# A sum over keys with its operands exchanged: exponentials stationary, keys moving, seven slots at once

## The chip, the cores and the metric

The kernel runs on the 8 cores of one Trainium2 chip, one program on every core with its own data. The metric is the device time of the slowest core in microseconds (us): the median of 3 runs of the kernel before is 216.98 us (216.65 to 234.3).

## The reference, cut to what matters

A layer of gated slot attention with a mixture of experts behind it, in fp32. T = 1024 rows, width 256, 16 heads of 128, M = 64 slots a head:

```python
q, k, v = heads(hs @ Wq.T), heads(hs @ Wk.T), heads(hs @ Wv.T)   # q and k then rotated
es  = exp(clip(hs @ Ws1.T @ Ws2.T + bs2));  enz = 1 / cumsum(es, rows)
A   = where(mask, q @ k.T * scale, 0)
ok  = enz * (A @ es)                       # A @ es over all earlier rows
qv  = softmax(ok, slots)
W2  = where(mask, (qv * enz) @ es.T, 0);   o = W2 @ v
x   = x + (norm(o) * silu(g)) @ Wo.T
x   = x + two-of-seven experts and a shared one (layernorm(x))
```

For the rows of other chunks `A @ es` is `q @ (k.T @ es)`: a sum `k.T @ es` over those rows, 128 x 64 for each head. That sum is what the change touches.

## The kernel before, in words

Each core owns 128 rows (slot 0) and holds up to seven chunks of earlier rows (slots 1 to 7; for chunks that do not come before the core's own the exponentials are 0). The 16 heads go in four groups of 4 (`g`), each with eight steps, one for each slot: `n = 8 g + s`, 32 steps in all. In step n the program does:

- TensorE: `keys(n)`, 6 float32r matmuls of 512 columns (L444); the late stages of the group before (`MIDDLE`); `slot_logits` (L459); `add_state(n - 1)`; the early stages of this group (`END`).
- DVE: `rotate_keys`, two products out of PSUM (L744, L745); `clip` (L757) and its share of the stages.
- POOL: `add_keys`, the sum of the two products (L1236); `add_slots`, the low half of the exponentials (L1245) and their running sum `acc` (L1253).
- ACT: `slot_exp` (L1037, L1038), and copies out of PSUM.

`add_state` (L463 on) has two halves. **The key sum** (L470): for each of 4 heads one fp32 matmul, the keys of the slot (128 x 128) stationary and the exponentials (64 columns) moving, into `S_bank`, 128 x 64 a head. **The value sum** (L480): 6 float32r matmuls into `E_bank`. After slot 7 DVE scales `S_bank` into `S` (L772); the matmuls `ok` (L568) read it. "ok open" (L562) comes ahead of them and does the core's own rows.

Every engine works its list in the order written; semaphores join them. The lists come from the tables `MIDDLE`, `END`, `LAST` and `TAIL`: an entry `("ok", 1)` at place s is the stage `ok` of the group before, in step s. `TAIL` is what is left after step 31, with the gate and output stages of the last groups (`LEFT`). Stages take three PSUM banks in turn, so a stage waits until the one three places earlier in the list has been read (`bank_before`). The stages in the order of their data: `cum` (a running sum of exponentials, then `enz` on DVE), `values_sum` (L544), `ok`, a softmax (DVE, ACT, DVE: L813 to L857), `p` (a turn, L493), `w2` (L577), `o open` and `o` (L583, L590), `og` on DVE (L840), its square sums on ACT (L1110), `og_back` (turn), `wo` and `wo more` (L601), and the addition into `xs` on DVE (L849). `projection_hi` and `projection_lo` split the weights of `v` and `gate` (ACT L1023, DVE L751); `sums_hi` and `sums_lo` split `acc` for `cum` (ACT L1049, DVE L766).

`values_sum` already has the form that the change brings to the key sum: the exponentials' side (`ET`, 64 columns of a head) is stationary, the weights of 128 columns move, and even heads write to PSUM partitions 0 to 63, odd ones to 64 to 127:

```python
last = pe.matmul(bk[M * (h % 2):M * (h % 2) + M, h // 2 * DH:(h // 2 + 1) * DH],
          ET[:, kt, h * M:(h + 1) * M], wv[g % 2][:, kt, h * DH:(h + 1) * DH],
```

## Time and profile before

| what | value |
|---|---|
| median of 3 runs | 216.98 us |
| the profiled execution, first to last instruction of its slowest core | 213.9 us |
| PE, DVE, POOL, ACT busy share of it | 93%, 66%, 51%, 38% |
| share of PE in the chain that ended last | 73% |
| key sum on PE (L470) | 28.6 us busy, 224 records |
| `values_sum` on PE (L544) | 4.6 us busy, 64 records |

The profile is of one execution; the time of that execution by the outer clock is not shown, so its span is set beside the median, which is 3.1 us longer. An fp32 matmul leaves two records (two weight loads, two passes), a float32r one leaves one. A busy time merges records that overlap, so what one record costs is read from the chain, where a run of records stands with the time that it held the engine. Step 8 begins with L444 at 55.33 us, step 9 at 61.88, step 17 at 100.23, step 25 at 138.57; the experts' part begins near 185.

### The profile page before, as it was taken

What the parts mean: (1) busy time and instruction counts of PE and PEld (TensorE: products, weight loads), DVE (VectorE), ACT (ScalarE), POOL (GpSimd) and SP (SyncE); (2) the same over time, 40 slices, a digit from 0 to 9 for tenths busy, and PEclk for the clock granted to TensorE, in tenths of its full rate; (3) what the DMA queues carried; (4) which work ended last, traced back from release to release, by engine and by line L of the source; (5) the groups of instructions that cost most, each with busy time, mean ns of one, the idle gap of its engine ahead of it and who ended that gap; (6) DMA issues with size and microseconds to landing.
All of it is one profiled execution on the core that took longest, in us unless ns stands there. A gap on an engine that the chain in (4) does not pass through costs nothing.

```text
span 213.9 us, 3662 instructions; the slowest of 8 cores (210.8 to 213.9 us)
## 1 busy us (share of the span) xinstructions
PE 198.3 (93%) x1315; PEld 174.4 (82%) x1315; DVE 141.6 (66%) x268; ACT 80.6 (38%) x199; POOL 109.5 (51%) x130
## 2 busy tenths in 40 slices
PE   7469599979999999999999999999999899899994
PEld 7457359868988998899899889989987777789983
DVE  1353976494988875688887568978748865642335
ACT  2152036634133367403344741315263044038440
POOL 2161754969636877932688794267779401200000
PEclk9969958999999999999999999999999999999999
DMA  5999843002019300150770006000000009920000
GB/s 106 224 321 307 312 164 100 0 27 74 0 9 297 141 0 3 41 155 6 121 319 0 3 2 193 5 0 0 5 0 0 2 15 302 324 102 0 0 0 25
DMA packets 5329, 19.80 MB, mean 93 GB/s; under 512 B 600, under 2 KB 1120, under 8 KB 5312
## 3 DMA queue, kind: packets, MB, share of 16 engines
q1 hardware_dynamic: 5312, 19.58, 29.7%
q8 instruction: 10, 0.16, 0.3%
q14 instruction: 7, 0.06, 0.1%
HBM read 19.44 MB, written 0.13 MB: 91 GB/s over the span
## 4 chain that ended last, share of the span: by engine, by line
PE 73%; DVE 9%; DMA 5%; issue 4%; SPq 3%; POOL 3%; ACT 2%; POOLq 0%; DVEq 0%; ACTq 0%
PE bank L444 17%; PE bank L470 10%; PE bank L480 9%; PE bank L651 7%; DMA w_in<-slot_w 5%; PE bank L534 3%; PE bank L676 3%; PE bank L502 3%; PE bank L493 2%; PE bank L459 2%; PE bank L601 2%; PE bank L590 2%; PE bank L577 2%; PE bank L583 2%; PE bank L568 2%
## 5 line engine op out<-in xcount | busy, mean ns | idle before, releaser
L444 PE MATMUL bank<-wk,hT 128*128 128x512 f32 x192 | 52.8, 411 | 0.0
L1236 POOL TENSOR_TENSOR k<-rk,rk 128x512 f32<-128x512 f32 x28 | 36.2, 1293 | 9.9 <-DVE rk L745 9.9
L444 PEld LDWEIGHTS bank<-wk,hT 128*128 128x128 f32 x192 | 35.0, 192 | 7.5 <-issue 1.0
L744 DVE TENSOR_TENSOR rk<-bank,turns_s 128x512 f32<-128x512 f32 x32 | 22.0, 687 | 22.1 <-PE bank L444 21.9
L470 PE MATMUL bank<-es,k 128*128 128x64 f32 x224 | 28.6, 270 | 0.4 <-POOL k L1236 0.3
L470 PEld LDWEIGHTS bank<-es,k 128*128 128x128 f32 x224 | 27.6, 193 | 1.3 <-ACT es L1038 0.7
L1245 POOL TENSOR_TENSOR es<-es,es 128x256 fp32r<-128x256 f32 x28 | 22.8, 814 | 10.2 <-ACT es L1038 10.0
L1037 ACT ACTIVATE es<-sclip,consts_s 128x256 fp32r<-128x256 f32 x28 | 14.3, 510 | 34.7 <-DVE sclip L757 19.3
L480 PE MATMUL bank<-es,h 128*128 128x256 f32 x168 | 26.6, 294 | 0.0
L745 DVE TENSOR_TENSOR rk<-bank,turns_s 128x512 f32<-128x512 f32 x32 | 21.7, 680 | 0.0
L480 PEld LDWEIGHTS bank<-es,h 128*128 128x128 f32 x168 | 21.7, 189 | 0.0
L1253 POOL TENSOR_TENSOR acc<-acc,es 128x256 f32<-128x256 f32 x24 | 18.9, 786 | 0.0
L459 PE MATMUL bank<-w,s 96*128 96x256 f32 x32 | 11.6, 362 | 4.1 <-DVE s L731 2.4
L1038 ACT ACTIVATE es<-sclip,consts_s 128x256 f32<-128x256 f32 x28 | 13.9, 497 | 0.0
L757 DVE TENSOR_SCALAR sclip<-bank 128x256 f32<-128x256 f32 x32 | 13.3, 415 | 0.1
L1260 POOL TENSOR_TENSOR qT<-rq 128x512 f32<-128x512 f32 x4 | 5.1, 1271 | 14.2 <-DVE rq L794 14.2
L459 PEld LDWEIGHTS bank<-w,s 96*128 96x128 f32 x32 | 6.3, 197 | 6.9 <-DVE sclip L757 3.8
L607 PE MATMUL bank<-ones 128*128 128x128 f32 x58 | 9.0, 323 | 1.1 <-POOL neghalf L1278 1.1
L1236 POOL TENSOR_TENSOR k_own<-rk,rk 128x512 f32<-128x512 f32 x4 | 5.1, 1276 | 9.3 <-DVE rk L745 9.3
L607 PEld LDWEIGHTS bank<-ones 128*128 128x128 f32 x58 | 8.7, 236 | 1.1 <-POOL neghalf L1278 1.1
L534 PE MATMUL bank<-vg,hT 128*128 128x512 f32 x36 | 9.4, 397 | 0.0
L849 DVE SCALAR_TENSOR_TENSOR xs<-bank,rstd,xs 128x256 f32<-128x256 f32 x16 | 7.7, 483 | 1.7 <-PE bank L601 1.0
(169 smaller groups left out, 352.2 us busy)
## 6 DMA issues: line engine op xcount, KB each, us to landing
wm_b<-wmoe SPq DMA_DIRECT2D x5, 768.0 KB, 11.1
wm_a<-wmoe SPq DMA_DIRECT2D x3, 768.0 KB, 9.5
wk_raw<-wk_in SPq DMA_DIRECT2D x4, 512.0 KB, 6.8
wv<-wv_in SPq DMA_DIRECT2D x4, 512.0 KB, 9.8
wq<-wq_in SPq DMA_DIRECT2D x4, 512.0 KB, 8.2
wg<-wg_in SPq DMA_DIRECT2D x4, 512.0 KB, 4.1
wo<-wo_in SPq DMA_DIRECT2D x4, 512.0 KB, 7.8
turns_s<-turns SPq DMA_DIRECT2D x2, 384.0 KB, 12.5
```

The lines of the kernel that those rows point to most:

```text
L444: last = pe.matmul(k_bank[n % 2][:], hT[:, a, kt, s * P:(s + 1) * P], wk[g % 2][:, b, kt, :], start=(a + b + kt == 0), stop=(b == 1 and kt ...
L459: pe.matmul(sl_bank[:, 0:GM], s96[:, s * P:(s + 1) * P], w96[:, g * GM:(g + 1) * GM], start=True, stop=True).then_inc(sl_full, 1)
L470: last = pe.matmul(S_bank[:, h * M:(h + 1) * M], k[n % 2][:, h * DH:(h + 1) * DH], es[n % 2][:, h * M:(h + 1) * M], start=(s == 1 and h == ...
L480: last = pe.matmul(E_bank[:, kt * GM:(kt + 1) * GM], h2[:, a, s - 1, kt * P:(kt + 1) * P], es2[n % 2][:, b], start=(s == 1 and kt + a + b ...
L534: last = pe.matmul(bk[:], hT[:, a, kt, 0:P], vg2[:, b, kt, :], start=(a + b + kt == 0), stop=(b == 1 and kt == KT - 1))
L607: pe.matmul(stage_banks[1][:, 0:P], ones[:], ones[:], start=True, stop=True)
L651: last = pe.matmul(dst[:, (i * KT + mt) * P:(i * KT + mt + 1) * P], matrix(2 * j + i, w)[:, kt, mt * P:(mt + 1) * P], rhs(i, kt), start=(k ...
L744: dve.tensor_tensor(rk[n % 2][0][:].rearrange("p (h s d) -> p h s d", h=G, s=2), src, cs, ALU.mult)
L745: dve.tensor_tensor(rk[n % 2][1][:].rearrange("p (h s d) -> p h s d", h=G, s=2), src[:, :, ::-1, :], sn, ALU.mult).then_inc(k_read, 1)
L1236: pool.tensor_tensor(dst[:], rk[n % 2][0][:], rk[n % 2][1][:], ALU.add).then_inc(k_ready, 1)
L1245: pool.tensor_tensor(es2[n % 2][:, 1], es[n % 2][:], es2[n % 2][:, 0].bitcast(F32), ALU.subtract).then_inc(es_lo, 1)
L1253: pool.tensor_tensor(acc[g % 2][:], acc[g % 2][:], es[n % 2][:], ALU.add).then_inc(acc_ready, 1)
```

## The change

The key sum gets its operands exchanged: for each head the exponentials (64 columns) are stationary and the keys (128 columns) move. The result is the transposed sum, 64 x 128, even heads in partitions 0 to 63 of `S_bank`, odd ones in 64 to 127. It isn't done slot by slot any more: the keys and exponentials of all seven slots of a group are kept (`k` has 8 buffers, `es` 7), and all 28 matmuls run in one go in the first step of the next group, behind the last value sum. In the last group slots 1 to 6 run in step 31 and slot 7 behind it. DVE scales the result into `St`; a new stage `S_turn` turns it with two transposes, and ACT copies it into `S`. The value sum stays slot by slot. The tables are reordered: `ok`, `p` and `o` come a step later, `values_sum` ahead of `q`, and `TAIL` is rewritten. POOL adds the keys in place, into the buffer that DVE wrote the first product to. Some tiles move to other addresses.

```diff
-        MIDDLE = ((("cum", 1),), (("ok open", 1), ("ok", 1)), (), (("w2", 1), ("o open", 1)),
-                  (("o", 1),), (("og_back", 1),), (), (("wo", 1), ("wo more", 1)))
-        END = ((("q", 0), ("values_sum", 1)), (("k_turn", 0),), (("p", 1), ("a", 0)), (("es_turn", 0),), (("v", 0),), (),
+        MIDDLE = ((("cum", 1),), (("S_turn", 1), ("ok open", 1)), (("ok", 1),), (), (("w2", 1), ("o open", 1)),
+                  (("o", 1),), (("og_back", 1),), (("wo", 1), ("wo more", 1)))
+        END = ((("values_sum", 1), ("q", 0)), (("k_turn", 0),), (("a", 0),), (("p", 1), ("es_turn", 0)), (("v", 0),), (),
...
-        TAIL = (("ok", 0), ("gate", 0), ("values_sum", 0), ("p", 0), ("og_back", 1), ("w2", 0), ("o open", 0), ("o", 0),
-                ("wo", 1), ("og_back", 0), ("wo more", 1), ("wo", 0), ("wo more", 0))
+        TAIL = (("S_turn", 0), ("gate", 0), ("ok", 0), ("values_sum", 0), ("og_back", 1), ("wo", 1), ("p", 0),
+                ("wo more", 1), ("w2", 0), ("o open", 0), ("o", 0), ("og_back", 0), ("wo", 0), ("wo more", 0))
...
+            def add_keys_state(g, slots):
+                if g > 0 and slots[0] == 1:
+                    pe.wait_ge(St_ready, g)
+                for s in slots:
+                    pe.wait_ge(es_ready, g * NC + s + 1)
+                    pe.wait_ge(k_ready, g * NC + s + 1)
+                    for h in range(G):
+                        at_m = M * (h % 2)
+                        last = pe.matmul(S_bank[at_m:at_m + M, h // 2 * DH:(h // 2 + 1) * DH],
+                                         es[s - 1][:, h * M:(h + 1) * M], k[s][:, h * DH:(h + 1) * DH],
+                                         start=(s == 1 and h < 2), stop=(s == PRE and h >= 2), skip_group_check=True)
+                if slots[-1] == PRE:
+                    last.then_inc(S_done, 1)
...
-                for h in range(G):
-                    last = pe.matmul(S_bank[:, h * M:(h + 1) * M], k[n % 2][:, h * DH:(h + 1) * DH],
-                                     es[n % 2][:, h * M:(h + 1) * M],
...
+                elif name == "S_turn":
+                    pe.wait_ge(St_ready, g + 1)
+                    turn(bk, St, NPAIR).then_inc(S_turned, 1)
...
+                if n == STEPS - 1:
+                    add_keys_state(NG - 1, range(1, PRE))
                 if n > 0 and (n - 1) % NC > 0:
                     add_state(n - 1)
+                if n > 0 and n % NC == 0:
+                    add_keys_state(n // NC - 1, range(1, NC))
...
+            add_keys_state(NG - 1, range(PRE, NC))
             add_state(STEPS - 1)
...
-                dve.tensor_scalar(S[:], S_bank[:, 0:GM], SCALE, None, ALU.mult).then_inc(S_ready, 1)
+                dve.tensor_scalar(St[:], S_bank[:, 0:NPAIR * DH], SCALE, None, ALU.mult).then_inc(St_ready, 1)
...
+                elif name == "S_turn":
+                    act.wait_ge(S_turned, g + 1)
+                    if g > 0:
+                        act.wait_ge(ok_full, g)
+                    act.activation(S[:], bk[:, 0:GM], ACT.Copy).then_inc(S_ready, 1)
...
+                    if g > 0:
+                        act.wait_ge(S_done, g)
+                        act.wait_ge(acc_ready, g * PRE)
+                    dst = es[s - 1]
...
-                pool.tensor_tensor(dst[:], rk[n % 2][0][:], rk[n % 2][1][:], ALU.add).then_inc(k_ready, 1)
+                pool.tensor_tensor(k[s][:], k[s][:], rk[n % 2][:], ALU.add).then_inc(k_ready, 1)
```

How the change moves the work, first on PE in steps 8 and 9 (names are the line, the operation and output<-inputs; in the kernel before the key sum is L470, in the changed one L476). Before:

```order
L556 MATMUL bank<-acc,ones_r 128x256 x2
L459 MATMUL bank<-w,s 128x256
L470 MATMUL bank<-es,k 128x64 x4
L480 MATMUL bank<-es_1,h 128x256 x6
L502 MATMUL bank<-hTo,wq 128x128 x8
L544 MATMUL bank<-wv,ET 64x128 x8
L444 MATMUL bank<-wk,hT 128x512 x6
L562 MATMUL bank<-es_own,aT 128x64 x4
L568 MATMUL bank<-S,qT 128x64 x4
```

and in the changed kernel:

```order
L572 MATMUL bank<-acc,ones_r 128x256 x2
L465 MATMUL bank<-w,s 128x256
L493 MATMUL bank<-es_1,h 128x256 x6
L476 MATMUL bank<-k,es 64x128 x28
L560 MATMUL bank<-wv,ET 64x128 x8
L515 MATMUL bank<-hTo,wq 128x128 x8
L450 MATMUL bank<-wk,hT 128x512 x6
L506 MATMUL bank<-first_s,St 128x128 x2
L578 MATMUL bank<-es_own,aT 128x64 x4
```

The 28 key matmuls stand together ahead of `values_sum`, which has their form, and `ok` (L584 there) has gone to step 10.

Second, PE from the running sum of the last group to the last turn of `p`, in the kernel before:

```order
L556 MATMUL bank<-acc,ones_r 128x256 x2
L562 MATMUL bank<-es_own,aT 128x64 x4
L470 MATMUL bank<-es,k 128x64 x4
L480 MATMUL bank<-es_1,h 128x256 x6
L568 MATMUL bank<-S,qT 128x64 x4
L534 MATMUL bank<-vg,hT 128x512 x6
L544 MATMUL bank<-wv,ET 64x128 x8
L493 MATMUL bank<-first_s,pnz 128x128 x2
```

and in the changed one:

```order
L572 MATMUL bank<-acc,ones_r 128x256 x2
L578 MATMUL bank<-es_own,aT 128x64 x4
L476 MATMUL bank<-k,es 64x128 x4
L493 MATMUL bank<-es_1,h 128x256 x6
L506 MATMUL bank<-first_s,St 128x128 x2
L550 MATMUL bank<-vg,hT 128x512 x6
L584 MATMUL bank<-S,qT 128x64 x4
L560 MATMUL bank<-wv,ET 64x128 x8
L506 MATMUL bank<-first_s,og 128x128 x4
L617 MATMUL bank<-wo,ogT_first 128x256 x2
L506 MATMUL bank<-first_s,pnz 128x128 x2
```

`ok` has moved behind the gate (L550), and `p` behind the turn and first output matmuls of the group before.

Third, DVE in the sixth step of a group, where the low half of the gate's weights is made; in the changed kernel:

```order
L770 TENSOR_TENSOR k<-bank,turns_s 128x512
L771 TENSOR_TENSOR rk<-bank,turns_s 128x512
L866 TENSOR_TENSOR og<-bank,sg 128x512
L783 TENSOR_SCALAR sclip<-bank 128x256
L777 TENSOR_TENSOR vg<-wg,vg 128x1024
```

Before, `og` stood one step earlier, so that here the two products and the clip came straight ahead of the split.

## Rows read from the trace of the kernel before

**Rows 1.** Cores: span, mean granted TensorE clock.
```profile
core 6: 213.9 us, clock 0.976
```

**Rows 2.** The page: the chain that ended last, by engine.
```profile
PE 73%; DVE 9%; DMA 5%; issue 4%; SPq 3%; POOL 3%; ACT 2%; POOLq 0%; DVEq 0%; ACTq 0%
```

**Rows 3.** Windows: length, busy of PE, PEld, DVE, ACT, POOL, granted clock, DMA share, GB/s.
```profile
31.20:60.00 28.80, 27.40 (x185) 24.87 (x184) 20.63 (x34) 13.83 (x28) 21.72 (x22) 0.96 0.12 38
61.88:100.23 38.35, 38.34 (x269) 34.64 (x267) 29.36 (x49) 15.58 (x37) 25.19 (x28) 1.00 0.29 90
100.23:138.57 38.34, 38.33 (x268) 34.62 (x266) 29.34 (x49) 15.58 (x37) 25.16 (x28) 1.00 0.31 90
138.57:172.44 33.87, 32.74 (x227) 29.57 (x226) 24.13 (x37) 12.04 (x31) 23.22 (x26) 1.00 0.00 1
```

**Rows 4.** The chain of waits at a group's end and behind: start, us held, what.
```profile
57.49 0.84 PE bank L470 x8
58.33 0.76 PE bank L480 x6
59.09 1.78 PE bank L502 x16
60.88 1.07 PE bank L544 x16
...
76.94 0.89 PE bank L590 x8
...
103.80 0.44 PE bank L493 x4
```

**Rows 5.** Weight loads by line: names, shapes, count, busy us, mean ns.
```profile
L470 PEld LDWEIGHTS bank<-es,k 128*128 128x128 f32 x224 | 27.6, 193 | 1.3 <-ACT es L1038 0.7 <-issue 0.4
L544 PEld LDWEIGHTS bank<-wv,ET 128*64 128x64 f32 x64 | 3.6, 136 | 0.7 <-issue 0.4
```

**Rows 6.** The chain in group 0, the features' matmuls and what followed.
```profile
38.38 1.40 PE bank L427 x6
...
46.51 0.42 DVE sclip L757
```

**Rows 7.** POOL's timeline, end of group 0: start, us, instruction, idle before it.
```profile
48.19 1.29 POOL L1236 TENSOR_TENSOR k<-rk,rk 128x512 f32<-128x512 f32 x1 [1.02 <-DVE rk L745]
...
54.14 0.75 POOL L1253 TENSOR_TENSOR acc<-acc,es 128x256 f32<-128x256 f32 x1
```

**Rows 8.** DVE's timeline, a split in step 4 and steps 5 to 7 of group 2.
```profile
112.45 1.50 DVE L751 TENSOR_TENSOR vg<-wv,vg 128x1024 fp32r<-128x1024 f32 x1
...
120.73 0.69 DVE L744 TENSOR_TENSOR rk<-bank,turns_s 128x512 f32<-128x512 f32 x1 [2.21 <-PE bank L444]
...
122.27 2.21 DVE L751 TENSOR_TENSOR vg<-wg,vg 128x1024 fp32r<-128x1024 f32 x1
...
128.01 0.69 DVE L803 SCALAR_TENSOR_TENSOR sg<-sg,bank 128x512 f32<-128x512 f32 x1 [2.01 <-ACT sg L1080]
...
132.70 0.42 DVE L766 TENSOR_TENSOR acc<-acc 128x256 fp32r<-128x256 f32 x1
```

**Rows 9.** PE's timeline: `cum` in step 24, the turn of `p` in the last group.
```profile
133.66 0.40 PE L556 MATMUL bank<-acc,ones_r 128*128 128x256 f32 x2
...
174.86 0.44 PE L493 MATMUL bank<-first_s,pnz 128*128 128x128 f32 x2
```

**Rows 10.** The chain of waits in the last group and behind it.
```profile
158.34 0.72 PE bank L444 x3
...
166.11 0.70 POOL acc L1253
...
168.55 0.50 PE bank L556 x2
...
172.44 0.43 DVE okz L813
...
173.36 0.44 DVE okd L817
...
180.99 0.59 ACT ogT_last L1118
```

**Rows 11.** ACT's timeline in the last group: the copy of V.
```profile
174.97 0.38 ACT L1090 ACTIVATE V<-bank 128x256 f32<-128x256 f32 x1 [0.25 <-PE bank L544]
```

More of the change, by code:

```diff
@@ L110, in build @@
         hTo = sb(ctx, "hTo", [P, KT, P])
-        ws1_s = sb(ctx, "ws1_s", [P, 2, KT, P], F32R)
-        w96_in = sb(ctx, "w96_in", [96, H * M + 1])
+        opening = ExitStack()
+        ws1_s = sb(opening, "ws1_s", [P, 2, KT, P], F32R)
+        w96_in = sb(opening, "w96_in", [96, H * M + 1])
+        opening.close()
+        V = sb(ctx, "V", [P, NPAIR * DH])
+        pnz = sb(ctx, "pnz", [P, GM])
+        enz = sb(ctx, "enz", [P, GM])
+        okz = sb(ctx, "okz", [P, GM])
+        okd = sb(ctx, "okd", [P, GM])
+        pexp = sb(ctx, "pexp", [P, GM])
+        past_opening = sb(ctx, "past_opening", [P, 8])
         w96_raw, one_s = w96_in[:, 0:H * M], w96_in[:, H * M:H * M + 1]
@@ L133, in build @@
         wo = [sb(ctx, f"wo{i}", [P, G, D]) for i in range(2)]
[L136 to L138 removed]
+        ffn = ExitStack()
+        hn2 = sb(ffn, "hn2", [P, D])
+        h2T = sb(ffn, "h2T", [P, KT, P])
+        prT = sb(ffn, "prT", [NE, P])
+        ffn.close()
+        rk = [sb(ctx, f"rk{i}", [P, GW]) for i in range(2)]
+        k = [sb(ctx, f"k{i}", [P, GW]) for i in range(NC)]
         sclip = [sb(ctx, f"sclip{i}", [P, GM]) for i in range(2)]
[L140 removed]
+        es = [sb(ctx, f"es{i}", [P, GM]) for i in range(PRE)]
         es2 = [sb(ctx, f"es2_{i}", [P, 2, GM], F32R) for i in range(2)]
@@ L158, in build @@
         esT = sb(ctx, "esT", [P, NPAIR, P])
-        enz = sb(ctx, "enz", [P, GM])
-        okz = sb(ctx, "okz", [P, GM])
         okmax = sb(ctx, "okmax", [P, G])
-        okd = sb(ctx, "okd", [P, GM])
-        pexp = sb(ctx, "pexp", [P, GM])
-        pnz = sb(ctx, "pnz", [P, GM])
         psum_row = sb(ctx, "psum_row", [P, G])
@@ L273, in build @@
         run = list(OPENING) + [x for n in range(STEPS) for x in at(MIDDLE, n) + at(END, n)] + list(TAIL)
-        read_out = {"cum": (enz_ready, 1), "values_sum": (V_ready, 1), "ok open": (okz_ready, 1), "p": (pT_ready, 2),
+        read_out = {"cum": (enz_ready, 1), "S_turn": (S_ready, 1), "values_sum": (V_ready, 1), "ok open": (okz_ready, 1), "p": (pT_ready, 2),
                     "w2": (w2T_ready, 1), "o open": (ssq_ready, 1), "og_back": (ogT_ready, 1), "wo": (wo_added, 4, 2),
@@ L740, in rotate_keys @@
                     dve.wait_ge(k_ready, n - 1)
+                if n >= NC:
+                    if s == 0:
+                        dve.wait_ge(kt_full, n // NC)
+                    else:
+                        dve.wait_ge(S_done, n // NC)
                 src = k_bank[n % 2][:].rearrange("p (h s d) -> p h s d", h=G, s=2)
```

44 lines of the change are left out of this document (12 added, 32 removed).

## The prediction

> **What bounds the kernel now.** I read the cores first: the slowest spans 213.9 us at a mean granted clock of 0.976 [rows 1]. All durations below come from this one execution. The median, 216.98 us, lies 3.1 us above that span; I take this distance as fixed and set the change of the span against the median.
>
> The chain of waits puts 73% on PE [rows 2]. Since busy shares are averages over stages, I then cut the span at the group starts [rows 3]. From step 9 to 17, and again to 25, PE is busy in 38.34 of 38.35 us at a granted clock of 1.00 (2.4 GHz), while DVE has 29.4 and POOL 25.2. Work taken off PE there shortens a group, until DVE or POOL is late. Group 0 (31.2 to 60) and the last group (138.57 to 172.44) are another matter: PE has about 1.1 to 1.4 us of holes in each, and the chain leaves PE. In group 0 it goes through DVE for 7 us behind the features' matmuls [rows 6], in the last group through POOL and `acc` into `cum` [rows 10].
>
> **What a key sum costs in either form.** The chain shows one slot's key sum (8 records) holding PE for 0.84 us: 105 ns a record [rows 4]. Only 64 columns move in it, but each record has its own 128-column weight load. The form of the change is that of `values_sum`: 64 stationary columns, 128 moving, halves of the partitions in turn. Its 16 records hold PE for 1.07 us, 67 ns each [rows 4], and its weight loads last 136 ns on average against 193 [rows 5]. Of those 1.07 us a part is paid once, where the form begins; the 28 matmuls stand directly ahead of `values_sum`, which pays that part already. From the nearest rows, a record of the 56 costs between 50 ns (16 x 50 = 0.8 us, leaving 0.27 for the entry) and 67 ns; I take 55, near the lower end, since the entry is not paid again. `q` (L502), with full weight loads and the same 128 moving columns, takes 1.78/16 = 111 ns [rows 4]: that is the price if the two halves do not run beside each other, and the upper bound.
>
> **The sum, by place.**
>
> 1. *Work on PE in a group.* Removed: 7 x 0.84 = 5.9 us. Added: 56 x 0.055 = 3.1 us, and two transposes at 0.44/4 each, 0.2 us [rows 4]. Net 2.6 us less. The scaling by DVE and the copy by ACT lie beside `values_sum`, `q` and the next keys (over 4 us of PE work).
>
> 2. *Group 0: no gain, +0.2 us.* Six key sums leave steps 2 to 7, but `cum` in step 8 waits for `acc`, and POOL works without a pause from 48.19 to 54.89 towards it [rows 7]. This row of 6.7 us keeps its length. It began with keys that waited for DVE, and DVE's chain started at the features' matmuls, 38.38 [rows 6]. Ahead of those stand two key sums, 1.7 us; most of this arrives. So `cum` comes 1.5 to 2.1 us earlier (the latter if DVE's low halves, then beside POOL's, go undisturbed); I take 2.0. Step 8 loses its own 0.84 and gains 3.1: +0.2 us at the start of step 9, between -0.1 and +0.8.
>
> 3. *Groups 1 and 2: -1.7 us each, -3.4.* PE alone would give -2.6. DVE gives part back. `og` now stands ahead of the split of the gate's weights in step 5, and PE loses three key sums in steps 5 to 7. On PE, from the end of the keys of step 5 (DVE's 120.73) to the second half of `cum` (133.66) [rows 8, 9] are 12.9 us; less 3 x 0.84, plus `o` at 0.89 [rows 4], makes 11.3. On DVE: products 1.2, `og` 0.6, clip 0.35, split 2.21, products and clip 1.5 [rows 8], then ACT's two exponentials 0.9 and `tanh` 0.6, which it does in this order, then from `sg` to the end of `acc`'s low half 5.1 (128.01 to 133.12) [rows 8]: 12.5 us. PE waits 1.2. A split may take 1.50 instead of 2.21 [rows 8], then 0.5. I take 0.9.
>
> 4. *Last group to `cum`: -5.5 us.* Step 25 starts 3.2 us earlier. Up to the end of the keys of step 29 (159.05 before [rows 10]) another three key sums and `o` go, and S_turn comes: -3.2 again, so 152.65. From there the chain before took 10.0 us (159.05 to 169.05) over products, POOL's keys and `acc` twice, ACT's and DVE's halves of it [rows 10]. `o` has moved into this step: its `og` (0.6), then its `rstd` on POOL (den and pow, 1.2, of which before nothing stood here) lengthen it by some 0.9, as ACT's squares partly lie beside POOL's keys. `cum` ends at 163.55, 5.5 us earlier. The six key sums put in step 31 (2.7 us) lie in the time that PE waits for `acc`.
>
> 5. *From `cum` to okz: +1.8.* Before 3.4 us (169.05 to 172.44) [rows 10]. Now in line on PE: ok open 0.84, slot 7's keys 0.5 and a change of form 0.2, value sum 0.76, S_turn 0.22, gate 1.4, ok 0.89, then on DVE `sg` with half its time ahead of okz: 5.2. The new turn and ACT's copy into `S` lie beside the gate.
>
> 6. *From okz to the turn of `p`: +1.5.* Before 2.4 us (172.44 to 174.86) [rows 9, 10]. Now okz to the end of okd 1.36 [rows 10], pexp 0.45, then ACT's copies of V, 0.38 [rows 11], and of the turned `og`, 0.7 (0.59 in the chain for the last one, [rows 10]), the first half of `wo` 0.86, then `p`: 3.9. Behind `p` the order is about as long as before: two additions on DVE come ahead of its copy, but an output stage that stood behind `o` is gone. I count 0.
>
> Sum: -5.5 + 1.8 + 1.5 = -2.2 us, at 211.7 us of span, or **214.8 us** beside the median. The experts' weights start to load when the gate of the last group is done, which is 6 us earlier, so no DMA is late.
>
> **The rivals.** A measurement of this kernel tells about 2% (4.3 us) from no change.
>
> *A. The losses of terms 3 and 6 do not come.* PE's rows are dense and most waits that I set up hang on 0.5 us. Without the stall in groups 1 and 2 (-1.8) and with `p` no later than before (-1.5) the sum is -5.5: 211.5 us. If in addition group 0 and the last one were PE's alone, all four groups would give 2.6: 206.6, which rows 7 and 10 speak against. Chance 0.24 for A, of which 0.04 beyond 210.
>
> *B. The gain is given back entirely.* Group 0 at its upper bound (+0.6), a full stall of 1.2 twice (+0.6), a record at 60 ns (+0.9): -0.1 us, 216.9. With DVE's two additions ahead of the copy of `p` counted in part (+0.6), 217.5. Chance 0.16. That the change does nothing on PE at all is excluded by the moved rows: 28 matmuls stand in one place.
>
> *C. The two halves do not overlap: slower.* The place is the 56 records of step 8, 16 and 24. In `values_sum` four records for one half of the partitions follow each other, here two, with two waits on semaphores between slots. If each record then costs what one of `q` does, 111 ns, a batch takes 6.2 us in place of 3.1: +3.1 in each of three groups and, as PE's pause before `cum` takes a part, +1.6 in the last one: 10.9 us over the forecast, 225.7 us. It decides from 88 ns a record: there the sum reaches +4.3 us (33/56 x 10.9 = 6.4 over the forecast). Against it speaks 67 ns with the entry [rows 4] at the same shapes. Chance 0.08. The Trainium skill ("TensorE: Matmul & The Clock Gate", Part 3) says that a weight load overlaps matmuls in flight only when its row group differs; all loads of the batch use all rows, so by that rule the 56 would queue and the time would be this rival's. The trace of `values_sum`, whose loads use all rows too, does not agree: 136 ns a load and yet 67 ns a record.
>
> **How the numbers follow.** The forecast, with its terms at either bound, holds from 212.7 to 216.5: chance 0.50. A has 0.24, B 0.16, C 0.08, and 0.02 is for anything else. The predicted time is the forecast's, 214.8. The range goes from 210.8 (into A) to 217.8 (over B); outside are C and the far end of A, and some tenth more. Faster by over 2% means below 212.6: nearly all of A, 0.23. Slower by over 2% means above 221.3: C and a little, 0.09. Within: 0.68.
>
> **What the profile after would show.** The key sum's line with 224 records and about 13 us of PE in the chain in place of 23.5; each batch about 3.1 us long. Step 9 at 62.1 (before 61.88), step 17 near 98.7, step 25 near 135.4. A wait of PE for DVE's `acc` of some 0.9 us ahead of the second half of `cum` in steps 16 and 24; none means A. In the last group `cum` ending near 163.5, okz near 168.7 and `p` near 172.6. Batches of 5 us or more mean C. The prediction is wrong if batches are fast and the group starts still do not move, or if the first step of the experts moves by more than 5 us.

## The result and the profile after

The changed kernel took 227.6 us in the median of its first four executions, 221.65 us in the profiled one; the ratio to the kernel before is 1.0244 [1.0169, 1.0319]. In two of these four executions two cores of one die ran at a lower clock and took over 10 us more, and the ratios here and below leave such executions out. Five further executions gave a median of 221.87 us and a ratio of 1.024 [1.0174, 1.0306]. The kernel has become slower by 2.4%, and by 1.7% at the least, where 214.8 us (210.8 to 217.8), a gain of 1%, had been forecast. The cores of the profiled execution, span and mean granted clock (before: [rows 1]):

```profile
core 5: 212.9 us, clock 0.992
...
core 7: 218.2 us, clock 0.977
```

The chain by engine is the second thing to see. PE had 73% of it [rows 2]:

```profile
PE 45%; DVE 20%; issue 10%; POOL 9%; ACT 6%; DMA 5%; SPq 3%; POOLq 0%; DVEq 0%; ACTq 0%
```

The kernel has gone from one that PE bounds to one that PE, DVE, ACT and POOL bound in turn. The windows between the starts of steps 9, 17, 25 and okz on core 7 (length, busy of PE, PEld, DVE, ACT, POOL, granted clock, DMA share, GB/s) answer to [rows 3]:

```profile
63.12:100.68 37.56, 35.56 (x272) 31.50 (x270) 28.92 (x48) 15.73 (x38) 25.26 (x28) 1.00 0.28 92
100.68:138.22 37.54, 35.56 (x272) 31.53 (x270) 28.90 (x48) 15.74 (x38) 25.24 (x28) 1.00 0.28 93
138.22:172.91 34.69, 31.80 (x237) 27.58 (x235) 25.34 (x40) 12.91 (x33) 22.46 (x26) 1.00 0.00 0
```

PE's work in a long group fell by 2.8 us (38.34 to 35.56), as forecast (2.6), but the group only by 0.8: PE now waits 2.0 us in it. The last row, from step 25 to okz, has 34.69 us where it had 33.87.

To see where the time went I measured the same points on every core: the keys of step 2 (a point shortly behind the loading), the starts of steps 9, 17, 25 and 29, DVE's reciprocal (the end of `cum`), okz, the last `og`, and the first statistics of the second layer norm. "Fall" is a drop of the granted clock from 1.00 to 0.50 (from 2.4 to 1.2 GHz) for some microseconds. Three windows of core 7 show it, with the columns as above: ahead of the batch in step 8, behind the pause there, and in the last output stage:

```profile
50.50:54.30 3.80, 2.02 (x10) 1.23 (x8) 2.73 (x6) 0.81 (x2) 3.52 (x4) 1.00 0.00 0
54.90:58.00 3.10, 3.10 (x25) 2.88 (x25) 2.59 (x4) 0.60 (x1) 1.27 (x1) 0.50 0.03 5
...
185.00:187.50 2.50, 2.50 (x7) 1.96 (x7) 0.83 (x2) 0.00 (x0) 0.20 (x1) 0.50 0.77 322
```

All eight cores in the table, in us:

| Stretch | Before | After | Forecast of the difference | Measured |
|---|---|---|---|---|
| step 2 to step 9 | 34.2 or 34.7; 36.8 with a fall at 26 | 36.2 or 36.7; 38.3 with a fall in step 8 | +0.2 | +2.0; +1.6 more with a fall in step 8 |
| steps 9 to 17, 17 to 25, each | 38.35 | 37.55 | -1.7 | -0.8 |
| step 25 to 29 | 18.91 | 16.64 | -3.2 | -2.3 |
| step 29 to the reciprocal | 11.61 | 12.81 | +0.9 | +1.2 |
| reciprocal to okz | 3.35 | 5.25 | +1.8 | +1.9 |
| okz to the last `og` | 6.68 | 9.06 | +1.5 | +2.4 |
| `og` to second layer norm | 5.91 | 5.91; 6.8 to 7.3 with a fall | 0 | 0; +0.9 to 1.4 |
| from there to the end | 28.9; 30.6 with a fall | 28.9 | 0 | 0 or -1.6 |

In the first row the cores are of two kinds in either kernel, 0.5 us apart, and the two part between steps 2 and 3, far ahead of the batch. So like goes with like: 34.2 with 36.2, 34.7 with 36.7. The three cores with a fall in step 8 are of the longer kind: their step 8 takes 12.7 us instead of 11.05, so that the fall costs 1.6 us there. The one core at 36.8 before is core 6, on which the rows for the prediction were read; its clock fell at 26.4 us.

On cores without any fall behind step 2, step 2 to the end takes 186.3 to 186.9 us before and 189.9 or 190.0 after. Core 5 is one of the shorter kind in both, with 186.35 and 189.88: 3.5 us more, and the rows of the table sum to 3.6. The falls come on top: 1.6 and 0.9 to 1.4 us, both on some cores, where the kernel before has 1.6 us on four.

**The batches.** The chain on core 7 (start, us held, what) shows the batch of group 0 and that of group 1, and `values_sum` behind the latter:

```profile
56.26 4.19 PE bank L476 x56
...
94.81 3.21 PE bank L476 x56
98.01 0.92 PE bank L560 x16
```

A record takes 57 ns (3.21 us over 56), close to the 55 taken. Group 0's batch stands in part under a fallen clock and takes 4.19. PE's timeline (start, us, group, in brackets the idle time ahead and what ended it) shows where it waits in a long group:

```profile
54.35 0.50 PE L572 MATMUL bank<-acc,ones_r 128*128 128x256 f32 x2 [1.53 <-DVE acc L792]
...
75.72 1.10 PE L593 MATMUL bank<-pT,esT 128*128 128x256 f32 x4 [1.22 <-ACT pT L1136]
...
93.23 0.47 PE L569 MATMUL bank<-es_own,msk_r 128*128 128x256 f32 x2 [0.78 <-DVE es_own L788]
```

The first line is group 0's `cum` in step 8: a pause of 1.53 us, and behind it the fall. Core 5 has the same pause, 1.52 us, and no fall. The two others are a long group's 2.0 us. The chain tells how the 1.22 us ahead of `w2` come about:

```profile
69.99 0.83 DVE okd L843
70.84 0.43 ACT pexp L1128
...
72.16 0.68 DVE aT L826
73.36 0.68 DVE rk L771
74.81 0.49 ACT es L1066
75.72 1.10 PE bank L593 x4
```

The copies of the turned `p` are short, but stand behind other work: DVE's behind `aT`, the keys' products and the clip, ACT's behind two exponentials that wait for that clip.

And in the tail of the last group:

```profile
173.38 1.15 PE L560 MATMUL bank<-wv,ET 128*64 128x128 f32 x16 [0.91 <-DVE okz L839]
...
176.03 1.10 PE L617 MATMUL bank<-wo,ogT_first 128*128 128x256 f32 x4 [0.92 <-ACT ogT_first L1151]
176.97 0.38 PE L506 MATMUL bank<-first_s,pnz 128*128 128x128 f32 x2
177.18 1.03 PE L617 MATMUL bank<-wo,ogT_first 128*128 128x256 f32 x4
178.78 1.10 PE L593 MATMUL bank<-pT,esT 128*128 128x256 f32 x4 [0.56 <-DVE pT L853]
...
182.80 0.63 PE L506 MATMUL bank<-first_s,og 128*128 128x128 f32 x4 [0.88 <-DVE og L866]
184.55 3.65 PE L617 MATMUL bank<-wo,ogT_last 128*128 128x256 f32 x8 [1.12 <-ACT ogT_last L1151]
```

Two pauses of 0.88 and 1.12 us near the end, and then eight records of `wo` that take 3.65 us; without a fall they take 1.97.

### The profile page after: what moved, and what is told of

The parts are those of the page before. It is cut to its first block, busy times and chain, and to the rows that moved or that the text cites. A ratio compares the mean times of both kernels' runs of the same rounds, so it can differ in the third digit from the quotient of the medians.

```text
span 218.2 us, 3683 instructions; the slowest of 8 cores (212.7 to 218.2 us)
## 1 busy us (share of the span) xinstructions
PE 191.3 (88%) x1323; PEld 165.0 (76%) x1323; DVE 140.6 (64%) x268; ACT 80.9 (37%) x203; POOL 109.0 (50%) x130
## 4 chain that ended last, share of the span: by engine, by line
PE 45%; DVE 20%; issue 10%; POOL 9%; ACT 6%; DMA 5%; SPq 3%; POOLq 0%; DVEq 0%; ACTq 0%
PE bank L672 7%; PE bank L450 6%; PE bank L476 5%; DMA w_in<-slot_w 5%; DVE rk L771 4%; PE bank L493 3%; PE bank L697 3%; PE bank L515 3%; POOL acc L1278 3%; POOL es L1270 3%; PE bank L550 3%; POOL k L1261 2%; DVE k L770 2%; PE bank L617 2%; PE bank L593 2%
## 5 line engine op out<-in xcount | busy, mean ns | idle before, releaser
L1261 POOL TENSOR_TENSOR k<-k,rk 128x512 f32<-128x512 f32 x32 | 41.7, 1303 | 12.6 <-DVE rk L771 12.1
L493 PE MATMUL bank<-es,h 128*128 128x256 f32 x168 | 26.4, 290 | 2.5 <-POOL es L1270 1.6
L770 DVE TENSOR_TENSOR k<-bank,turns_s 128x512 f32<-128x512 f32 x32 | 21.9, 685 | 9.9 <-PE bank L450 9.6
L1270 POOL TENSOR_TENSOR es<-es,es 128x256 fp32r<-128x256 f32 x28 | 24.8, 884 | 2.2 <-ACT es L1066 2.0
L493 PEld LDWEIGHTS bank<-es,h 128*128 128x128 f32 x168 | 22.5, 193 | 4.3 <-POOL es L1270 2.6
L771 DVE TENSOR_TENSOR rk<-bank,turns_s 128x512 f32<-128x512 f32 x32 | 21.7, 679 | 0.0
L476 PE MATMUL bank<-k,es 128*64 128x128 f32 x224 | 14.5, 288 | 0.1
L476 PEld LDWEIGHTS bank<-k,es 128*64 128x64 f32 x224 | 13.1, 145 | 1.2 <-issue 0.9
L623 PE MATMUL bank<-ones 128*128 128x128 f32 x58 | 10.7, 363 | 1.1 <-POOL neghalf L1303 1.1
L623 PEld LDWEIGHTS bank<-ones 128*128 128x128 f32 x58 | 10.4, 276 | 1.2 <-POOL neghalf L1303 1.1
L550 PE MATMUL bank<-vg,hT 128*128 128x512 f32 x36 | 9.4, 397 | 0.0
L515 PE MATMUL bank<-hTo,wq 128*128 128x128 f32 x64 | 8.1, 280 | 0.0
```

Source lines behind the costliest of these rows:

```text
L476: last = pe.matmul(S_bank[at_m:at_m + M, h // 2 * DH:(h // 2 + 1) * DH], es[s - 1][:, h * M:(h + 1) * M], k[s][:, h * DH:(h + 1) * DH], st ...
L493: last = pe.matmul(E_bank[:, kt * GM:(kt + 1) * GM], h2[:, a, s - 1, kt * P:(kt + 1) * P], es2[n % 2][:, b], start=(s == 1 and kt + a + b ...
L550: last = pe.matmul(bk[:], hT[:, a, kt, 0:P], vg2[:, b, kt, :], start=(a + b + kt == 0), stop=(b == 1 and kt == KT - 1))
L623: pe.matmul(stage_banks[1][:, 0:P], ones[:], ones[:], start=True, stop=True)
L770: dve.tensor_tensor(k[s][:].rearrange("p (h s d) -> p h s d", h=G, s=2), src, cs, ALU.mult)
L771: dve.tensor_tensor(rk[n % 2][:].rearrange("p (h s d) -> p h s d", h=G, s=2), src[:, :, ::-1, :], sn, ALU.mult).then_inc(k_read, 1)
```

## The experiments

"Group" is the stretch from step 9 to 17, which is the same from 17 to 25 within 0.1 us in each of these kernels. Every one starts from the changed kernel, unless it says otherwise. The kernels were measured in four sets, each on another chip and each with its own runs of the kernel before: medians 216.13 us beside the first four experiments, 215.84 beside the next four, 216.2 beside the next three and 215.92 beside the last three.

**The same kernel again.**

> The changed kernel once more, as the yardstick of this set. All theories: 221 to 223 us, 4 to 6 us over the kernel before. Its cores will differ by whether TensorE's granted clock falls to 1.2 GHz near 55 us and near 182 to 188 us: cores without either span about 213, with the late one 215 to 216, with both 217 to 218.

Measured: 221.87 us, 1.024 [1.0174, 1.0306]; the group 37.55, step 2 to 9 36.2 (38.25 on the three cores with a fall at 54.7 to 56.9 us). The loss repeats, and other cores have the fall than in the first trace.

**The copies of p ahead.** In step 3 of a group, DVE copies the turned `p` ahead of the keys' products and ACT ahead of its exponentials:

```
+                early_p = n > NC and n % NC == 3
+                if early_p:
+                    stage("p", n // NC - 1)
                 rotate_keys(n)
```

> Only ACT's and DVE's copies of the turned p are moved, in step 3 of groups 1 to 3: on ACT ahead of the two exponentials, on DVE ahead of the two key products. My theory (w2 waits 1.2 us a group for these copies, which stand behind the key products, the clip and the exponentials): the wait ahead of w2 goes, steps 3 and 4 of three groups are 1.0 to 1.2 us shorter, cum of the last group ends 2 to 3.5 us earlier; 3 us off the time. Rival (the split of the gate's weights on DVE sets the pace of a group, and a wait removed in step 4 comes back ahead of cum): the wait ahead of cum, 0.78 us, grows to 1.5 or more, and the time falls by less than 1.5 us.

Measured: 219.92 us, 1.0174 [1.0097, 1.0251]; the group 37.15, only 0.4 less, and 2.0 us off the whole, between the two theories. PE's timeline shows what came next:

```profile
74.43 1.02 PE L593 MATMUL bank<-pT,esT 128*128 128x256 f32 x4
...
77.80 1.63 PE L550 MATMUL bank<-vg,hT 128*128 128x512 f32 x6 [0.63 <-DVE vg L777]
```

The wait ahead of `w2` has gone, and one of 0.63 us for the split of v's weights stands behind it; ahead of `es_own` it is 0.88 instead of 0.78. So 0.8 of the 1.2 us did not come back. The split takes 2.19 us instead of 1.27. First POOL and DVE of the changed kernel, then of this one:

```profile
74.11 1.27 POOL L1261 TENSOR_TENSOR k<-k,rk 128x512 f32<-128x512 f32 x1 [0.52 <-DVE rk L771]
75.19 1.27 DVE L777 TENSOR_TENSOR vg<-wv,vg 128x1024 fp32r<-128x1024 f32 x1
75.38 1.67 POOL L1270 TENSOR_TENSOR es<-es,es 128x256 fp32r<-128x256 f32 x1
```

```profile
75.29 1.27 POOL L1269 TENSOR_TENSOR k<-k,rk 128x512 f32<-128x512 f32 x1 [1.61 <-DVE rk L771]
75.46 2.19 DVE L777 TENSOR_TENSOR vg<-wv,vg 128x1024 fp32r<-128x1024 f32 x1
76.56 1.68 POOL L1278 TENSOR_TENSOR es<-es,es 128x256 fp32r<-128x256 f32 x1
```

What counts is POOL's addition of the keys, which had begun ahead of the split. It still runs for 0.19 us of the split in the changed kernel and for 1.10 here, and those 0.91 us more are what the split takes more. POOL's `es` begins behind the split's start, and there POOL pays: 1.67 us where it takes 0.74 elsewhere. The splits of the kernel before fit in: 0.42 us beside an addition begun earlier and 1.50 long, 1.12 and 2.21.

**The old tail.** TAIL in the order of the kernel before, with S_turn put in front:

```
-        TAIL = (("S_turn", 0), ("gate", 0), ("ok", 0), ("values_sum", 0), ("og_back", 1), ("wo", 1), ("p", 0), ...
+        TAIL = (("S_turn", 0), ("gate", 0), ("ok", 0), ("values_sum", 0), ("p", 0), ("og_back", 1), ("w2", 0), ...
```

> Only the list behind the last step is put back to the order of the kernel before (p ahead of the turn and the output stage of the group before), with the turn of the key sum and the gate in front. My theory (the order of the tail costs 2.1 us: p comes 4.1 us behind okz instead of 2.4, and w2's output 0.7 us later still): from okz to the last addition into xs 2 us less, and fewer cores with a lowered clock there; 2 to 3 us off the time. Rival (the tail's length is set by the softmax and by ACT, whatever the order): under 0.7 us.

Measured: 217.57 us, 1.0091 [1.004, 1.0141]. From okz to `og` 6.49 us instead of 9.06, below the kernel before, and no core falls in the tail any more. The new order of the tail alone thus costs 2.6 us on every core and leads to the falls at 181 to 187 us. The whole is 4.3 us less by the medians, more than either theory said.

**Filling the pauses.** Matmuls of ones, which nothing needs, in PE's pauses: six ahead of the second half of `cum` in step 8, fifteen at five places of the tail.

```
+                    if g == 0:
+                        fill(6)
                     pe.wait_ge(acc_lo, g + 1)
```

> The changed kernel with matmuls of ones added where TensorE waits: 6 in step 8 between the halves of cum, and 3, 3, 2, 3 and 4 ahead of values_sum, the last but one wo, w2, the last og_back and the last wo. They go to the key sum's bank, which nothing reads then. My theory (the pauses make the granted clock fall to 1.2 GHz on some cores near 55 us and near 182 to 188 us, and the work that follows runs at half speed: 1.5 us at step 8, 1 to 1.5 us at the last output stage): no core shows a fall at either place, and the slowest cores are 2 to 3 us shorter. Rival (the falls do not come from the pauses, or cost nothing on the path): the falls stay or the time does, within 0.7 us. If the fill is too long it costs up to 1 us itself.

Measured: 219.69 us, 1.0135 [1.0066, 1.0203]. No fall near 55 us nor at 181 to 187 on any core, and all other stretches stay the same; the median is 2.2 us less. So the pauses made the clock fall. On three cores it now fell at 189 to 191 us instead, behind the pauses around the second layer norm's turn, and those cores took 30.5 to 30.7 us from there to the end instead of 28.9. With the pauses filled at one place, part of the falls came at the next.

**All heads in one half of the partitions.** The key sums of all four heads are written to the same 64 partitions (so the sum is not the reference's), with the same records and sizes.

```
-                        last = pe.matmul(S_bank[at_m:at_m + M, h // 2 * DH:(h // 2 + 1) * DH],
+                        last = pe.matmul(S_bank[0:M, h * DH:(h + 1) * DH],
```

> All four heads of the key sum write to the same half of the partitions (0 to 63), at different columns; the sum that is used afterwards is therefore not the reference's. My theory (57 ns a record in the changed kernel, since two halves run beside each other): without a second half each record costs about 107 to 111 ns, a batch of 56 records 6.0 to 6.2 us in place of 3.2, and a group is 2.8 to 3.0 us longer. Rival (64 stationary columns alone make a record cheap, the halves have nothing to do with it): batches stay at 3.2 us.

Measured: 231.42 us in one execution; the group 40.6, 3.05 more. The batch in the chain:

```profile
99.09 6.26 PE bank L475 x56
```

112 ns a record instead of 57, as expected. In the trace of the changed kernel the records start in pairs, 6 ns apart and a pair every 109 ns; here single records start every 109 ns. The saving comes from the two halves running beside each other, and is gone when they cannot.

**Slot by slot.** The new form, but each slot's key sum in the step behind it, where the old one stood:

```
+                if n > 0 and (n - 1) % NC > 0:
+                    add_keys_state((n - 1) // NC, ((n - 1) % NC,))
                     add_state(n - 1)
```

> The changed kernel with the key sum of a slot in that slot's own step again, in the new form, ahead of its value sum, instead of 28 matmuls at once. My theory (the form is cheap, the batch piles up work where nothing covers it, while in group 0 and in the last group PE waits for POOL in other steps): each key sum holds PE for 0.5 to 0.65 us (8 records at 57 ns and the change of form); from step 2 to step 9 it takes 34 to 35 us instead of 36.2, and no core shows the clock's fall near 55 us; the long groups stay within 0.7 us of 37.55; 2 to 3 us off the time. Rival (batching matters, since each slot pays the entry): steps 2 to 9 take as long as with the batch and the long groups are 1 us longer.

Measured: 223.13 us, 1.0343 [1.0265, 1.0422]; the group 38.79, 1.24 more than with the batch, but step 2 to 9 34.7 to 34.9 us on four cores and 35.4 on the others, instead of 36.2 to 36.7. A slot's key sum holds PE for 0.59 us, and the value sum behind it for 0.90 instead of 0.71:

```profile
45.55 0.59 PE bank L476 x8
46.14 0.90 PE bank L493 x6
```

Eight records at 57 ns would be 0.46 us. Together it is 0.78 us a slot with what the value sum takes more, seven times 5.5 us, against 3.2 for the batch: the changes between the forms cost PE 0.13 and 0.19 us a slot, which a batch pays once. Each theory got one half: group 0 gained, and the long groups lost over 1 us. In group 0, though, where POOL sets the pace, the pieces lie in time that PE has to spare, and the batch doesn't.

**Combined.** The early copies of p, the old tail, six filling matmuls in step 8, and for the last group's S_turn the bank of the logits (free by then), so that it needn't wait for one of the three stage banks:

```
-        FREED = {..., ("wo", NG - 1): (sl_bank, clip_ready)}
+        FREED = {..., ("wo", NG - 1): (sl_bank, clip_ready),
+                 ("S_turn", NG - 1): (sl_bank, clip_ready)}
```

> Three edits together: the copies of p first, the old order behind the last step with the turn in the bank of the logits, so that values_sum does not wait for okz, and 6 filling matmuls in step 8. If they add up: 2 (copies), 4.3 (tail, with its clock) and 1 to 2 (the clock in step 8), less 0.9 more for values_sum: 214.5 to 216 us, about the kernel before. If a wait moves on each time (the rival): 217 or more.

Measured: 215.4 us, 0.9994 [0.9959, 1.003]: level with the kernel before, as expected if the three add up. From okz to `og` 6.48, but 7.6 to 8.0 on three cores, and 1.5 more ahead of okz on a fourth; on these four the clock fell at 166 to 174 us.

**The old order of the groups.** The same without the early copies, but with the whole order of the kernel before (`ok` in step 1, `p` in step 2 and so on); only S_turn comes at the end of step 0.

```
-        MIDDLE = ((("cum", 1),), (("S_turn", 1), ("ok open", 1)), (("ok", 1),), (), (("w2", 1), ("o open", 1)), ...
+        MIDDLE = ((("cum", 1),), (("ok open", 1), ("ok", 1)), (), (("w2", 1), ("o open", 1)), ...
```

> The new key sum in one batch, but with all stages in the steps of the kernel before (ok in the step behind the batch, p in the third, o in the fifth); the turn of the sum stands at the end of the batch's step, behind values_sum and q. Old tail and 6 filling matmuls as in e6_combo. My theory (it is the later ok, p and o that make PE wait 2 us a group for DVE and ACT, not the smaller load on PE): the waits ahead of w2 and cum are under 0.3 us, a long group takes 36.0 to 36.4 us instead of 37.55, and the time is 212 to 214 us, under the kernel before. Rival (with less on PE, DVE and POOL set the pace of a group in any order): 37.0 us or more a group, 215 to 217 us.

Measured: 216.02 us, 0.9999 [0.9967, 1.0031]; the group 37.27, step 29 to the reciprocal 11.60. The order moved by the change thus costs 0.3 us a group and 1.2 us in the last one, but even the old order doesn't give PE's 2.6, as the rival had said: in a long group PE waits 0.45 us for DVE's split of the gate's weights and 0.61 for `es_own`. On seven of eight cores the clock fell at 168 to 175 us. PE's timeline on core 3:

```profile
172.05 0.41 PE L511 MATMUL bank<-first_s,pnz 128*128 128x128 f32 x2 [1.75 <-DVE pnz L890]
172.30 0.60 PE L511 MATMUL bank<-first_s,og 128*128 128x128 f32 x4
173.07 1.63 PE L600 MATMUL bank<-pT,esT 128*128 128x256 f32 x4 [0.17 <-DVE pT L860]
174.49 1.91 PE L606 MATMUL bank<-V,pT 128*128 128x128 f32 x8
```

A pause of 1.75 us, and right behind it 1.63 and 1.91 us for what takes 1.10 and 1.05 elsewhere.

**Filling those too.** That kernel, with six filling matmuls also ahead of the second half of `cum` in the last group, two ahead of its `values_sum` and seven ahead of its `p`:

```
             for name, g in TAIL:
+                fill({('p', 0): 7, ('values_sum', 0): 2}.get((name, NG - 1 - g), 0))
                 stage(name, g)
```

> The changed kernel with the order of work and the tail of the kernel before, a bank of its own for the turn of the last key sum, and matmuls of ones that are not needed where TensorE would pause: six ahead of the second half of the cumulative sum in the first group and in the last one, two ahead of the values' sum and seven ahead of p in the last group. Theory 1 (a pause before work on the path lowers the granted clock, and that costs 1.2 to 1.5 us in the last group): no clock fall between 160 and 180 us on any core, 6.5 us from okz to og on all of them instead of 7.98, and 1.0 to 1.5 us off the whole against the same kernel without the last group's filling (216.0): 214.5 to 215.0, a ratio of 0.993 to 0.997 to the kernel before. Theory 2 (the filling stands in the way of the work it precedes, about as long as the pause it fills): from okz to og 7.5 us or more on all cores, and 216 us or above.

Measured: 215.36 us, 0.9958 [0.9926, 0.9989]. No fall from 160 to 180 us on any core; from okz to `og` 6.81 on all of them. Theory 1 in the mechanism, and its ratio; the time gained less than it said, 0.7 us against 1.0 to 1.5. Six of eight cores now fell at 183 to 187.5 us and took 1.6 us more there.

**Group 0 slot by slot.** In addition, the key sum of the first group alone in its steps.

```
+                    if n <= NC:
+                        add_keys_state(0, ((n - 1) % NC,))
```

> The kernel of the last expectation with one more edit: in the first group alone the key sum is taken slot by slot, in the step after each slot, in the new form; the two long groups and the last one keep the batch. Theory 1 (the first group's batch of 3.2 us stands behind DVE's and POOL's chain with nothing to overlap it, while the long groups gain from the batch): the stretch from step 2's keys to the start of step 9 takes 34.8 us instead of 36.2, the long groups stay at 37.2 to 37.3, and the whole is 1.4 us less than that kernel: about 213.2, a ratio of 0.987. Theory 2 (the time saved at the start of step 9 is lost again in the first long group, because DVE and POOL, which set its pace, are no earlier): the long group from step 9 grows by 0.7 us or more, and the whole gains less than 0.7 us.

Measured: 215.23 us, 0.9936 [0.9905, 0.9967]; step 2 to 9 still 36.4 us. Neither theory: it neither gained 1.4 nor lost it in the next group (37.28).

**The kernel before, filled.** The same matmuls at the same places of the kernel before.

> The kernel before with the same filling matmuls at the same four places, nothing else changed. Theory 1 (the kernel before has no clock fall on its path up to 180 us, so the filling has nothing to give back): 1.00 within 0.003, the long groups at 38.35 us and from okz to og 6.7 us. Theory 2 (what the filling gives the changed kernel it gives any kernel of this kind): 0.995 or less, with less time from okz to og than 6.4 us.

Measured: 219.06 us, 1.0148 [1.0096, 1.0199]. Neither again: it became slower, step 2 to 9 by 1.3 us and okz to `og` by 1.9, at about 0.21 us for each filling matmul. Where PE has no pause they are work like any other; in the last group's `cum`, where it has one, six of them cost 0.2 us together. This suggests what happened in the run ahead of it: slot by slot, group 0 had no pause in step 8 left to fill, and the six ate the gain. The next run tests it.

**The best of it.** Without the six in step 8; five instead of seven ahead of `p`; and around the second layer norm's turn three more ahead of it and two behind it.

```
-            keep_busy(12)
+            keep_busy(15)
             pe.wait_ge(ln2_rows, 1)
             turn(bank[6], hn2, KT).then_inc(ln2_t_full, 1)
+            for _ in range(2):
+                pe.matmul(bank[7][:, 0:P], ones[:], ones[:], start=True, stop=True)
```

> The batch in the long groups and the last one, the key sum slot by slot in the first group alone, the order and the tail of the kernel before, a bank of its own for the turn of the last key sum. Filling matmuls of ones: six ahead of the second half of the cumulative sum in the last group, two ahead of the values' sum, five ahead of p, three more in the pause before the second layer norm's turn and two ahead of the router; none in step 8, since six of them there took about 1.3 us in the kernel before with filling (step 2 to step 9 went from 34.2 to 35.5 us). Theory 1 (the filling in step 8 ate what the slot by slot form gives the first group, and the late clock fall at 184 to 188 us costs each core that has it 1.6 us in the first expert products, 4.5 us instead of 2.9): step 2 to step 9 takes 34.9 to 35.2 us, the expert products 2.9 us on all cores, and the whole is 212.5 to 213.5, a ratio of 0.983 to 0.988. Theory 2 (the first group is held by DVE and POOL whatever the form of the key sum once the order is the old one, and the cores that fall late are not the ones that end last): step 2 to step 9 stays at 36.4, and the ratio is 0.992 or more.

Measured: **212.88 us, 0.9827 [0.978, 0.9874]**, faster than both kernels. Step 2 to 9 35.1 or 35.6 us, the group 37.27, okz to `og` 6.48, from the second layer norm to the end 28.9 on all cores, and from step 2 to the end 184.3 to 185.0. Behind step 2, the only falls on the way are two at 26 us. Theory 1. The spans of two cores:

```profile
core 2: 208.5 us, clock 0.984
core 3: 210.9 us, clock 0.984
```

**The kernel before with the same five.**

> The kernel before with five more matmuls of ones in the pauses around the second layer norm's turn, nothing else. Theory 1 (the late clock fall costs the kernel before 1.6 us on its slowest cores, so that part of its time was never the form's): the stretch from the second layer norm to the end takes 28.9 us on all cores, where four of eight had 30.6, and the median falls by 0.5 to 1.5 us, a ratio of 0.993 to 0.998. Theory 2 (the clock falls anyway, later, or the matmuls stand in the way): 1.00 or more.

Measured: 214.5 us, 0.996 [0.9919, 1.0002]; from step 2 to the end 186.2 or 186.7 us on seven cores; one core still took 30.3 us at the end. The interval reaches 1, so the gain in the whole is not clear of the noise; the stretches show where it comes from. The first products of the experts on core 7 of the kernel before, and on core 0 of this one:

```profile
186.44 4.50 PE L651 MATMUL bank<-h2T,wm_a 128*128 128x128 f32 x24
```

```profile
187.21 2.92 PE L653 MATMUL bank<-h2T,wm_a 128*128 128x128 f32 x24
```

The kernel before itself had been paying 1.6 us on the cores that fell late. This is also the fair yardstick for the best kernel: beside it the best one is 1.6 us less by the medians, 1.3% less by the two ratios, and 1.9 us less from step 2 to the end on cores of the same kind. The rest of its gain comes from the five matmuls, which the kernel before can have as well.

**The changed kernel, filled in the same way.** The filling of the fourth run above and these five; the pause of 1.19 us ahead of the last group's `cum` stays.

> The changed kernel with the filling in step 8 and in the tail as in the filled kernel before it (219.7), and with the five matmuls around the second layer norm's turn as well. Theory 1 (with every fall on the path taken away, what is left of the loss is the form and the order alone): from step 2 to the end 189.9 to 190.5 us on all cores, 218.5 to 219 for the whole, and against the kernel before with the same five matmuls 3.3 us more, a ratio of about 1.015 to 1.018. Theory 2 (the loss is the clock's in the main): within 0.007 of the kernel before with the five matmuls.

Measured: 218.24 us, 1.008 [1.0045, 1.0115]. From step 2 to the end 189.8 to 190.4 us on six cores, 3.6 us more than the kernel before has with its five (186.2 or 186.7); the other two fell at 167 us, between `cum` and okz, and took 1.5 more. Theory 1 by the stretches: with the falls away, the form in its order is still slower. By how much in the whole is less sure: by the medians, 218.24 over 214.5, it is 1.7%, as theory 1 said, by the two ratios, 1.008 over 0.996, it is 1.2%, between the theories.

## Why the prediction was wrong

**What held.** The batch: 57 ns a record against 55, and PE's work in a group 2.8 us less against 2.6. Rival C did not come; the run with all heads in one half shows that the two halves' overlap is why. By the Trainium skill ("TensorE: Matmul & The Clock Gate", Part 3), a weight load overlaps matmuls in flight only when its row group differs. The measurement decides against that here: all loads use all rows, and 57 ns with the halves in turn against 112 ns without shows that the columns' half matters. Term 5 (`cum` to okz) came at +1.9 against +1.8, with okz behind DVE's `sg` as it had said.

**Term 2, group 0: +0.2 forecast, +2.0 measured.** The failing step is "`cum` comes 1.5 to 2.1 us earlier". Core 5 has no fall behind step 2 in either trace. DVE's split of `w`, which follows the features, and the last low half of `acc`, before and after; step 2 begins at 24.43 and at 23.02 us:

```profile
37.84 1.12 DVE L860 TENSOR_TENSOR w<-w_in,w 32x768 fp32r<-32x768 f32 x1
...
53.12 0.41 DVE L766 TENSOR_TENSOR acc<-acc 128x256 fp32r<-128x256 f32 x1
```

```profile
35.88 1.68 DVE L886 TENSOR_TENSOR w<-w_in,w 32x768 fp32r<-32x768 f32 x1
...
50.92 1.02 DVE L792 TENSOR_TENSOR acc<-acc 128x256 fp32r<-128x256 f32 x1 [1.07 <-ACT acc L1077]
```

Counted from step 2, the split of `w` began 0.55 us earlier, not 1.7. It then took 0.56 us more and the low half 0.61 more, each beside POOL's addition of the keys for longer than before, and the second half of `cum` began only 0.3 us earlier. PE has 1.5 us of pause ahead of it, and the batch of 3.2 us stands uncovered behind it: from there to step 9 it is 2.3 us more, as forecast. The slot by slot run shows it from the other side: without the batch, the stretch is 1.3 us shorter, 34.7 to 34.9 on the shorter kind of core. The rows of this term came from core 6, the only one whose clock had fallen at 26.4 us, behind step 2.

**Term 3, groups 1 and 2: -1.7 forecast, -0.8 measured.** Not PE's work was mis-sized but its waits, 2.0 us against 0.9, and their place: 1.2 of them stand ahead of `w2` in step 4, where I had looked at no engine. `ok` and `p` come a step later than before, and ACT's and DVE's copies of `p` fell behind the next keys' products, clip and exponentials. I had followed DVE only from step 5 to `cum`. The other wait, 0.78 us against the 0.9 taken, is right in part by luck. It stands ahead of the first half of `cum`, for `es_own`, and the split that I had counted with 2.21 us took 1.22, as it runs beside POOL's addition of the keys for only 0.13 us:

```profile
83.89 1.22 DVE L777 TENSOR_TENSOR vg<-wg,vg 128x1024 fp32r<-128x1024 f32 x1 [0.31 <-ACT vg L1049]
```

Even the old order leaves a group at 37.27, 1.5 us short of the 2.6, and 1.06 of it are waits for DVE.

**Term 4: -3.2 to step 29 forecast, -2.3 measured; then +0.9 against +1.2.** The same wait ahead of `w2`, a third time; with the early copies of `p` the stretch is 0.6 us shorter, and 0.3 stay unexplained. The second part was about right, and the run with the old order confirms its cause: with `o` back in its old step it is 0.

**Term 6: +1.5 forecast, +2.4 measured.** To `p` it came at +1.6, though the parts named for it sum to 3.75 us and not to 3.9, which is +1.35. What failed is "about as long as before: I count 0" for the stretch behind `p`: +0.7. DVE's copy of `p` stands behind its two additions, and PE waits 0.56 us for it; rival B had counted them with 0.6. The run with the old tail shows that the order alone did all of the 2.4.

**No term: the granted clock.** I had read it only as averages over windows, 1.00 in the long groups, and given pauses no price beyond their own length. The pause of 1.53 us in step 8 brings 1.6 us more on three of eight cores, and those of the tail 0.9 to 1.4 on six. With the pauses filled, both are gone. Nor had I seen that the kernel before loses 1.6 us to a fall on half its cores: the rows for it, 4.50 us on core 7 against 2.92 on core 4 for the same 24 records, were in its trace.

Together, without falls: terms 2 to 6 missed by 1.8, 1.8, 1.2, 0.1 and 0.9 us, 5.8 in all, which takes the forecast -2.2 to +3.6, the sum of the rows; core 5 has +3.5. In the chances, rival B had the right sign and the right kind of causes (group 0 at its bound, full stalls), but at 0.16 and 217.5 us it was far too small. I had added it from the bounds of the waits that I listed, and the losses came from waits that I did not list.

**Open.** Why seven cores fall at 168 to 175 us in the kernel with the old order and only four in the combined one, with the same pause of 1.75 us in both, I cannot say. That DVE's splits take longer beside POOL's addition of the keys is read from the timelines, and was not tried by itself.

## What to carry to other kernels

When work is taken off the bounding engine, follow each small copy that the moved stages need, on every engine and in every step, through what stands ahead of it in its queue; a short copy behind a wait sets the pace. A batch is worth its saved changes of form only where the engine has no slack; where another engine sets the pace, the pieces are free and the batch is not. And price a pause of TensorE together with the matmuls behind it on all cores, those of the kernel before too: filling matmuls cost 0.2 us each where there is no pause, and give back 0.9 to 1.6 us on a core whose clock would have fallen.

## What the runs showed of the hardware

- Matmuls with 64 stationary columns and 128 moving, fp32: 57 ns a record if the two halves of the partitions take turns, in pairs that start 6 ns apart; 112 ns if all go to one half.
- Going from one form to the other costs 0.1 to 0.2 us: the value sum took 0.90 us instead of 0.71 behind a slot's key sum of the new form, and that key sum 0.59 where eight records at 57 ns are 0.46.
- A pause of 1.5 to 1.75 us was followed by a granted clock of 1.2 GHz on some cores and not on others in the same execution, and so were two pauses of 0.88 and 1.12 us behind each other: eight records of `wo` took 3.65 us instead of 1.97. The pause of 1.22 us ahead of `w2`, three times in each trace of a kernel that has it, was followed by no fall on any core. Matmuls on ones in the pause kept the clock up.
- DVE's split of 128 x 1024 weights took 1.27, 1.50, 2.19 and 2.21 us. Each is 1.08 us, within 0.01, and the time that POOL's addition of the keys, begun earlier, still ran beside it: 0.19, 0.42, 1.10 and 1.12 us. Where POOL's `es` began behind the split, POOL took 1.67 us instead of 0.74. Copying `p` ahead of the keys' products was enough to bring the addition and the split together, and two thirds of what it had saved were lost again.
